# A decoder layer with routed experts on one core: statistics in the attention loop one batch a unit, the first feed-forward's second product by features, identity products before the loops, and a shorter routing tail

### Which function is being tuned?

```
x1 = norm(x + attn(x)),  attn: ln -> q,k,v (16 heads of 8) -> relu + 0.001 ->
     num = qp @ (kp.T v), den = qp @ sum(kp) -> att @ wo = attn_out; add1 = attn_out + x
     h = gelu(ln2(add1) @ w1 + b1);  out2 = gelu(h @ w2 + b2);  attn(x) = out2 + add1
x2 = norm(x1 + cross(x1, ctx)):  q,k normalised per head, rope on q, softmax(q k) v, @ out_w
h  = int(x2[:, 0] + x2[:, 1]) mod 8;  experts h and h + 1 (mod 8), each with weight 1/2
y  = norm(x2 + sum of relu(x2 @ W1e + b1e) @ W2e + b2e)
```

### What does the change do?

- `AHEAD` is 2: a block is announced when two more are issued, and SP reads three row numbers instead of five before its first load.
- K and V of a batch are one product of 256 columns; ScalarE's copy of V now waits for VectorE's copy of K. KP x V and the sum of KP are one product of 129 columns (V1 has a column of ones).
- `ffn2` gives features in the rows: four products of 512 columns, the bias in the Gelu, and a new `ffn_rows` transposes the result after the Gelu; `first_sum` reads it from PSUM. queries and rotate stand behind ffn2 and before `ffn_rows`.
- Identity products are added: 7 and 11 in the first attention's output, 5 in the feed-forward, 3, 3, 3 and 14 in the tail.
- In the loop the statistics of groups 0 and 1 are one batch a unit (`row_stats`), `inv_std_x2` of groups 0 and 1 comes three units later, `ranks(0)` and `place(0)` four units later, and the four scatters of group 0 wait for units 49, 51, 53 and 55 instead of 45, 47, 49 and 51 (counted from 0).
- `experts` on VectorE works on two columns of x1 + cross and needs neither normalised rows nor `whole_parts`; GpSimd normalises group 2, VectorE group 3 after its counting. The running sum of slots is one product and one reduction.

```diff
-AHEAD = 4
+AHEAD = 2
...
-            row = slot_rows(0, AHEAD + 1)
+            row = slot_rows(0, 3)
             sp.wait_ge(s_pad, 16)
             sp.wait_ge(s_sort, 16 * B)
             sp.wait_ge(s_sc, 4 * B)
             for n in range(SLOTS + 1):
-                at = row[n] if n <= AHEAD else slot_rows(n, n + 1)[0]
+                at = row[n] if n < 3 else slot_rows(n, n + 1)[0]
...
-                for i in range(2):
-                    for j in range(GB):
-                        last = mm(ps[:, 4 + 2 * (g % 2) + i, j * P:(j + 1) * P],
-                                  blk(LNT, g * GB + j), (WK, WV)[i], start=True, stop=True)
-                    last.then_inc(s_kv, 1)
+                for j in range(GB):
+                    last = mm(ps[:, 4 + 2 * (g % 2) + j // 2, (j % 2) * 2 * P:(j % 2 + 1) * 2 * P],
+                              blk(LNT, g * GB + j), WKV, start=True, stop=True)
+                last.then_inc(s_kv, 1)
...
-                    mm(ps[:, g % 2, j * P:(j + 1) * P], blk(KP, b), blk(V, b), start=True, stop=True)
-                    last = mm(ps[:, 2 + g % 2, j:j + 1], blk(KP, b), K["ones"][:, 0:1], start=True, stop=True)
+                    last = mm(ps[:, 2 * (g % 2) + j // 2, (j % 2) * 2 * P:(j % 2) * 2 * P + P + 1], blk(KP, b), V1[:, b, :], start=True, stop=True)
...
+                    keep_clock(7, 4)
                     variances(0, 2)
             pe.wait_ge(s_attTs, G)
+            keep_clock(11, 4)
...
-                    pe.wait_ge(s_g2, g - 1)
-                for j in range(GB):
-                    o = ps[:, 2 + g % 2, j * P:(j + 1) * P]
-                    for c in range(NF):
-                        mm(o, HT[g % 2][:, c, j * P:(j + 1) * P], W2[:, c, :], start=(c == 0), stop=False)
-                    last = mm(o, K["row0"], rows[:, 0, :], start=False, stop=True)
-                    if j == 1 and g == 1:
-                        queries(0)
-                    if j == 1 and g == 2:
-                        pe.wait_ge(s_t2, 1)
-                        queries(1)
-                    if j == 2 and g == 3:
-                        rotate(1)
+                    pe.wait_ge(s_y, g - 1)
+                for c in range(NF):
+                    last = mm(ps[:, 2 + g % 2, :], W2[:, c, :], HT[g % 2][:, c, :], start=(c == 0), stop=(c == NF - 1))
                 last.then_inc(s_f2, 1)
+            def ffn_rows(g):
+                pe.wait_ge(s_g2, g + 1)
+                transposes(2 + g % 2, LNT, g, s_yT)
...
+                    keep_clock(5, 1)
                     x1_T(0)
                 if g == 3:
                     rotate(0)
...
                     x1_T(1)
                 if g >= 1:
                     ffn2(g - 1)
+                if g == 2:
+                    queries(0)
+                if g == 3:
+                    pe.wait_ge(s_t2, 1)
+                    queries(1)
+                if g == 4:
+                    rotate(1)
+                if g >= 1:
+                    ffn_rows(g - 1)
...
-                    if b == 2 * GB + 3:
+                    if b == 3 * GB:
...
-                if u == 4 * (2 * GB + 2) + 2:
+                if u == 4 * (2 * GB + 3) + 2:
...
+            pe.wait_ge(s_max, 4 * B)
+            keep_clock(3, 0)
             results_T(B - 1)
+            keep_clock(3, 0)
             rows_T(G - 1)
+            keep_clock(3, 0)
             project(G - 1)
             pe.wait_ge(s_ranked, G - 2)
             ranks(G - 2)
+            keep_clock(14, 0)
...
-                act.wait_ge(s_kv, 2 * g + 2)
-                nc.scalar.copy(V[:, cs(g)], ps[:, 5 + 2 * (g % 2), :]).then_inc(s_v, 1)
+                act.wait_ge(s_kp, g + 1)
+                nc.scalar.copy(V1[:, g * GB:(g + 1) * GB, 0:P].rearrange("p (n j) e -> p n j e", n=2), kv_rows(g)[:, :, :, 1, :]).then_inc(s_v, 1)
...
+            def gelu_rows(g):
+                act.wait_ge(s_f2, g + 1)
+                A(LNT[:, cs(g)], ps[:, 2 + g % 2, :], ACT.Gelu, bias=B2C).then_inc(s_g2, 1)
...
-                if g >= 1:
-                    act.wait_ge(s_f2, g)
-                    A(LNT[:, cs(g - 1)], ps[:, 2 + (g - 1) % 2, :], ACT.Gelu).then_inc(s_g2, 1)
+                if g == 1 or g == G:
+                    gelu_rows(g - 1)
...
-                if r == 2 and b > GB and b % GB == 3:
-                    inv_std_x2(b // GB - 1)
+                if r == 1 and b >= 2 * GB and b % GB == 0:
+                    inv_std_x2(b // GB - 2)
+                if u == 4 * (3 * GB + 3) + 2:
+                    inv_std_x2(2)
...
-                dve.wait_ge(s_g2, g + 1)
+                dve.wait_ge(s_yT, g + 1)
                 dve.wait_ge(s_2x, g + 1)
-                tt(LNT[:, cs(g)], LNT[:, cs(g)], X[:, cs(g)], ALU.add).then_inc(s_y, 1)
+                tt(LNT[:, cs(g)], ps[:, 2 + g % 2, :], X[:, cs(g)], ALU.add).then_inc(s_y, 1)
...
+            def row_stats(g, j):
+                b = g * GB + j
+                nc.vector.bn_stats(st[:, b, :], blk(N, b)).then_inc(s_st, 1)
+                n_st[0] += 1
+                if j == GB - 1:
+                    dve.wait_ge(s_st, n_st[0])
+                    for b in range(g * GB, (g + 1) * GB):
+                        last = nc.vector.bn_aggr(mv[:, 3, b, :], st[:, b, :])
+                    last.then_inc(s_y2, 1)
...
-            def whole_parts(g):
...
+                SUM, WHOLE = (rt[:, n, bs] for n in range(2))
+                dve.wait_ge(s_ers, g + 1)
+                step(tt(two[:, :, :], rows_of(N, g)[:, :, 0:2], mv[:, 3, bs, 0:1].to_broadcast([P, GB, 2]), ALU.subtract))
+                step(tt(two[:, :, :], two[:, :, :], rstd[:, 3, bs][:, :, None].to_broadcast([P, GB, 2]), ALU.mult))
+                step(tt(SUM, two[:, :, 0], two[:, :, 1], ALU.add))
+                step(tt(above[:, :, :], SUM[:, :, None].to_broadcast([P, GB, 2 * BOUND]),
+                        whole_at[:, None, :].to_broadcast([P, GB, 2 * BOUND]), ALU.is_ge))
+                step(nc.vector.tensor_reduce(WHOLE, above[:, :, :], AX.X, ALU.add))
+                step(tt(above[:, :, :].rearrange("p b (e m) -> p b e m", e=NE),
+                        WHOLE[:, :, None, None].to_broadcast([P, GB, NE, 2 * BOUND // NE]),
+                        same_expert[:, None, :, :].to_broadcast([P, GB, NE, 2 * BOUND // NE]), ALU.is_equal))
+                step(nc.vector.tensor_reduce(OH[:, bs, :], above[:, :, :].rearrange("p b (e m) -> p b e m", e=NE), AX.X, ALU.add))
 
...
-                if r == 0 and b > GB and b % GB == 3:
-                    mean_var(lambda b: blk(N, b), 3, b // GB - 1, s_y2)
-                if u == 4 * (3 * GB + 3) + 3:
-                    normalise_x2(2)
-                if u == 4 * (2 * GB + 3):
+                if b > GB and b % GB == 3 and b < 3 * GB:
+                    row_stats(b // GB - 1, r)
+                if u == 4 * (3 * GB + 3):
+                    mean_var(lambda b: blk(N, b), 3, 2, s_y2)
+                if u == 4 * 3 * GB:
                     place(0)
             place(1)
...
-            whole_parts(2)
...
             place(G - 2)
-            normalise_x2(G - 1)
-            whole_parts(G - 1)
             experts(G - 1)
             count_experts(G - 1)
+            normalise_x2(G - 1)
             place(G - 1)
...
+            step(tt(summed[:, :, :], cnt[:, 0, :][:, None, :].to_broadcast([P, NE, NE]), up_to, ALU.mult))
+            step(nc.vector.tensor_reduce(first[:, 1:NE + 1], summed[:, :, :], AX.X, ALU.add))
...
-                pool.wait_ge(s_x2 if g < 2 else s_x2v, g % 2 + 1)
+                pool.wait_ge(s_x2 if g < G - 1 else s_x2v, g + 1 if g < G - 1 else 1)
                 for b in range(g * GB, (g + 1) * GB):
                     if g == 0:
-                        pool.wait_ge(s_sc, 46 + 2 * b)
+                        pool.wait_ge(s_sc, 50 + 2 * b)
...
+            normalise_rows(2)
             scatter(2)
             scatter(3)
```

More of the change, by code:

```diff
@@ L85, in constants @@
     small[:, 224:224 + SLOTS + 1] = P * np.arange(1, SLOTS + 2)[None, :]
+    k = np.arange(1, BOUND + 1, dtype=np.float32)
+    small[:, 256:256 + 2 * BOUND] = np.concatenate([k, np.nextafter(-k, np.float32(0))])[None, :]
+    small[:, 288:320] = (np.arange(NE)[:, None] + NE * np.arange(2 * BOUND // NE)[None, :]).reshape(1, -1)
+    small[:, 320:320 + NE * NE] = (np.arange(NE)[None, :] <= np.arange(NE)[:, None]).reshape(1, -1)
     return np.ascontiguousarray(np.concatenate([mats[n].astype(np.float32) for n in CONSTS] + [small], 1))
@@ L147, in decoder_layer @@
         slot_end = C[:, len(CONSTS) * P + 224:len(CONSTS) * P + 224 + SLOTS + 1]
+        whole_at = C[:, len(CONSTS) * P + 256:len(CONSTS) * P + 256 + 2 * BOUND]
+        same_expert = C[:, len(CONSTS) * P + 288:len(CONSTS) * P + 320].rearrange("p (e m) -> p e m", e=NE)
+        up_to = C[:, len(CONSTS) * P + 320:len(CONSTS) * P + 320 + NE * NE].rearrange("p (e k) -> p e k", e=NE)
         WA = sb("WA", [P, 4, P])
-        WQ, WK, WV, WO = (WA[:, n, :] for n in range(4))
```

(16 more changed lines are left out.)

61 lines of the change are left out of this document (22 added, 39 removed).

### What did one profiled run look like?

The page is one execution under the profiler, slowest core; times in us unless marked ns, Lnnn a source line. Parts: engine busy times, 40 slices in busy tenths (PEclk is TensorE's granted clock), DMA queues, the critical chain, the costliest instruction groups (busy, mean ns, idle before and its releaser), DMA issues.

```text
span 333.6 us, 7470 instructions
## 1 busy us (share of the span) xinstructions
PE 267.9 (80%) x2423; PEld 204.0 (61%) x2423; DVE 183.0 (55%) x655; ACT 152.5 (46%) x375; POOL 114.0 (34%) x186
## 2 busy tenths in 40 slices
PE   0798967578969988778989899971189999999980
PEld 0587847353755865444555545651179999999980
DVE  3741464761214468687877840457625666666660
ACT  2233215346578765286767555412024444444440
POOL 4000004710422432454417166044403444333441
PEclk9999999779979999999999955555579999999996
DMA  7902003810799655439740010050032200000000
GB/s 211 289 6 65 1 2 94 176 13 3 163 219 215 217 101 133 58 98 233 133 117 5 3 35 1 2 158 33 32 75 65 71 26 24 16 18 12 3 17 16
DMA packets 26642, 26.37 MB, mean 79 GB/s; under 512 B 2895, under 2 KB 23120, under 8 KB 26610
## 3 DMA queue, kind: packets, MB, share of 16 engines
q1 hardware_dynamic: 24996, 23.16, 29.3%
q0 software_dynamic: 1328, 2.75, 2.4%
q10 hardware_dynamic: 288, 0.07, 0.1%
HBM read 16.85 MB, written 9.29 MB: 78 GB/s over the span
## 4 chain that ended last, share of the span: by engine, by line
PE 61%; DVE 16%; ACT 10%; issue 5%; DMA 2%; POOL 2%; SPq 1%; DVEq 1%; ACTq 1%; POOLq 0%
PE ps L806 10%; PE ps L795 9%; PE ps L680 5%; PE ps L658 5%; PE ps L563 4%; PE ps L388 3%; PE ps L419 2%; DVE M L1161 2%; DVE st L1034 2%; PE ps L696 2%; PE ps L718 2%; PE ps L460 2%; DVE N L1046 2%; PE ps L800 1%; PE ps L413 1%
## 5 line engine op out<-in xcount | busy, mean ns | idle before, releaser
L978 ACT ACTIVATE CTX<-ps 128x512 f32<-128x512 f32 x64 | 37.7, 601 | 30.6 <-PE ps L658 24.5
L1161 DVE TENSOR_REDUCE M<-ps 128x4 f32<-128x512 f32 x64 | 42.9, 686 | 15.3 <-PE ps L623 15.0
L1017 ACT ACTIVATE KPK<-ps,EB 128x128 f32<-128x128 f32 x80 | 24.7, 360 | 37.1 <-PE ps L795 35.2
L795 PE MATMUL ps<-QPK,EW 128*128 x320 | 39.1, 275 | 0.4 <-ACT QPK L1002 0.4
L806 PE MATMUL ps<-EW,KPK 128*128 128x128 f32 x320 | 39.5, 276 | 0.0
L1496 POOL DMA_INDIRECT out_dram<-ADD,tok_u x21 | 21.0, 1001 | 50.3 <-DVE ADD L1330 50.3
L795 PEld LDWEIGHTS ps<-QPK,EW 128*128 128x128 f32 x320 | 37.4, 192 | 0.8 <-issue 0.8
L806 PEld LDWEIGHTS ps<-EW,KPK 128*128 128x128 f32 x320 | 37.2, 191 | 0.0
L658 PE MATMUL ps<-QPK,KPK 49*128 49x128 bf16 x256 | 28.6, 239 | 4.2 <-ACT CTX L978 2.7
L658 PEld LDWEIGHTS ps<-QPK,KPK 49*128 49x128 bf16 x256 | 16.3, 102 | 18.9 <-issue 14.6
L1475 POOL DMA_INDIRECT sorted_scratch<-KVS,posu x16 | 15.6, 977 | 29.7 <-issue 12.6
(11 more groups left out here) (219 smaller groups left out, 547.3 us busy)
## 6 DMA issues: line engine op xcount, KB each, us to landing
k_packed_scratch<-PART SPq DMA_DIRECT2D x24, 128.0 KB, 2.4
KPK<-k_packed_scratch SPq DMA_DIRECT2D x8, 384.0 KB, 6.8
q_packed_scratch<-PART SPq DMA_DIRECT2D x24, 128.0 KB, 2.5
QPK<-q_packed_scratch SPq DMA_DIRECT2D x8, 384.0 KB, 5.7
EW<-in_eW_dram SPq DMA_DIRECT2D x1, 2048.0 KB, 13.8
KPK<-sorted_scratch SPq DMA_DIRECT2D x24, 66.0 KB, 1.8
X<-in_x_dram SPq DMA_DIRECT2D x4, 256.0 KB, 4.6
C<-in_constants_dram SPq DMA_DIRECT2D x1, 640.0 KB, 6.1
```

What stands on the lines that cost most here:

```text
L795: last = mm(ps[:, c // 2, (c % 2) * P:(c % 2 + 1) * P], EW1[:, e, (c % NF) * P:(c % NF + 1) * P], XST[:, bass.ds(t * P, P)], start=True, s ...
L978: A(EXPS[:, u % 4, :], ps[:, 2 + u % 2, :], ACT.Exp).then_inc(s_exp, 1)
L1017: last = A(HE[:, c, :], ps[:, k, (c % 2) * P:(c % 2 + 1) * P], ACT.Relu, bias=EB1[:, h, c:c + 1])
L1161: nc.vector.tensor_reduce(M[:, b % RING, c:c + 4], bank_rows(u % 2), AX.X, ALU.max).then_inc(s_max, 1)
```

### How long did it take before?

| | |
|---|---|
| three runs | 335.0, 336.15, 336.81 us; median 336.15 us |
| the profiled execution | 335.52 us, of which the span from first to last instruction is 333.6 us |
| mean granted clock | 0.894 |
| TensorE busy | 267.9 us (80%) |
| VectorE, ScalarE, GpSimd busy | 183.0 (55%), 152.5 (46%), 114.0 us (34%) |
| stages, us from the span's start | first attention to 72, feed-forward to 124, maxima ahead to 140, loop 140 to 218, routing tail to 245, slots to 322, end to 333.6 |

### What happened to the run time?

Faster: a run takes 3.8% less time than it did.

The changed kernel takes 323.61 us (median of four runs, 322.96 to 335.39), the kernel before on the same chip 336.48 (four runs, 335.0 to 337.03). It is faster: the ratio is 0.962, 95% interval 0.957 to 0.967. The forecast was 321.5, with a range of 316.5 to 328.5. The profiled run took 324.2 us, with a span of 322.4. The run of 335.39 showed a lower granted clock (0.890 against 0.943 to 0.949) and is left out of the ratio; the experiments show that such runs belong to the subject.

The account below looks back on a forecast made before the run. TensorE's waits and its clock, at half from 191.5 to 246 us, were taken as the bound. Terms -1.9 - 2.0 - 2.0 - 5.6 - 1.7 - 1.1 = -14.3 from 335.5 gave 321.2 profiled; forecast 321.5, range 316.5 to 328.5.

Parts of the forecast that it names:

- signs of being wrong: The prediction is wrong if the clock falls at another place, or ffn_rows holds TensorE over 1 us a pass.
- First attention: KP x V and its single column as one product, less a new wait for the K copy: -1.9 us.
- Identity products, 57 to 72 us: Seven and eleven products fill waits in the first attention's output; at full clock later work shortens: -2.0 us.
- the clock dips anyway: Bound of the term for identity products at 57 to 72 us: the filling then gains 0.
- Feed-forward: Four 512-column products a pass, gain limited by the pack of queries: -2.0 us, bounds -2.7 and -1.0.
- Loop: Split statistics hide under the maxima and the clock stays full until unit 55 or later: -5.6 us.
- the piece of 1.9 us that preceded the fall is gone: Loop: argument against the clock falling as before, since VectorE's one-piece statistics, aggregation and place(0) are split up.
- GpSimd binds behind unit 55 and TensorE stands some 4 us: Loop end: GpSimd needs 11.1 us from unit 55 before ranks(1); TensorE waits and the clock falls again.
- Tail: Routing tail from ranks(1): shorter experts(3) and scan, eight scatters without a gap: -1.7 us, bounds 0 and -3.6.
- Before the slots: VectorE's register loads move behind its first copy, so TensorE no longer waits for the second slot copy: -1.1 us.
- (a): Rival: the loop's clock falls as before or at unit 52; loop gains 2.0 instead of 5.6, 325 us; chance 0.29.

Follow-up runs that it names:

- j: Changed kernel plus ten identity products before the first scores, the experts' second weights loaded after unit 56, and group 1 routed before group 0's scatters: 320.57 to 336.57 us.
- b: Kernel before with only the split statistics and the later ranks(0), place(0), standard deviations and scatters: 331.72 to 336.52 us, ratio 0.997.
- c: Changed kernel without the 7 and 11 identity products in the first attention's output: 324.02 to 337.68 us.
- a: Changed kernel with the statistics of groups 0 and 1 again in one piece of four, place(0) staying late: 322.41 to 329.7 us.
- g: Changed kernel with the second feed-forward layer by rows again and the queries inside the pass: 319.69 to 338.1 us.
- d: Changed kernel plus ten identity products in the wait for packed queries before the first maxima products: 327.86 to 330.12 us.
- f: Changed kernel with GpSimd normalising and routing group 1 before it scatters group 0: 324.06 to 335.16 us.
- h: Kernel d, with the first half of the experts' second weights loaded only after unit 56: 318.91 to 330.27 us.
- e: Changed kernel without the 3 + 3 + 3 + 14 identity products behind the loop: 323.05 to 330.14 us.
- k: Kernel h plus eight identity products before maxima products 8 and 9 and 24 in the loop, TensorE's wait for the exponential moved: 323.88 to 325.42 us.
- l: Kernel k with six identity products in the loop instead of 24: 320.12 to 322.08 us, median 321.26.
- i: Changed kernel with only the first half of the experts' second weights loaded after unit 56: 317.76 to 330.67 us, ratio 0.955.

### Why was the prediction right, and where it was wrong?

The time was within 2.1 us of the forecast; profiled run against profiled run, 324.2 against 321.2, it was 3.0 off. Four of the six terms held in size (first attention, feed-forward, loop, before the slots). The cause given for the largest did not, and that its size came out is in part luck: in the changed kernel's profiled run the clock did not fall in the loop, while one of its four runs took 335.39 us. One of the prediction's own signs of being wrong did appear: the clock fell at other places, at 67.2 and 121.9 us. The other did not: TensorE's longest wait in front of the new transposes was 0.78 us.

- **First attention**, -1.9: measured -1.9 (the second keys product at 40.8 instead of 42.7). Right, with two small errors that cancel: the long product costs 0.24, not 0.22, so twelve save 2.5 us and not 2.7; and the products start 0.5 us later behind the copies, not 0.7.
- **Identity products, 57 to 72 us**, -2.0: in the profiled run +0.8, that is, later. The half-clock stretch was not removed but moved, to 67.2 to 74.1, and variances(0, 3) starts at 74.93, 1.1 earlier than before, of which 1.9 was the first attention's. From variances(0, 2) to variances(0, 3) the kernel before took 14.7 us and the changed one 15.5. Of eleven profiles with these products nine have no such stretch and take 13.2 to 13.3, 1.4 less than before; the changed kernel's own and j's have it. Without the products (before, b, c) all three have half clock somewhere here, but c, with its short stretch, takes 13.5 us. So the products themselves are worth some 0.3 us by this comparison, not 2. The failed step was "if the clock stays full" as a yes or no; the bound of 0, "the clock dips anyway", was too kind, since the work behind the products then runs at half clock. The waits do not tell the two cases apart: a waits 0.85, 0.37, 0.37 and 0.37 us in front of the transposes and keeps its clock, the changed kernel waits 0.86, 0.37 and 0.37 and loses it.
- **Feed-forward**, -2.0: measured -2.05 (first maxima products 3.2 earlier, less the 1.1 from before it). The size is right, its parts are not the forecast ones: g, with the layer by rows and the rest of the change, is 0.8 slower up to this point than the changed kernel. The other 1.25 of the 2.05 comes with the clock, which before was at half from 95.4 to 98.8 us, behind a wait of 2.65 us, and is full there in g and in the changed kernel. The pack of queries binds, as said. What was mis-sized is the dip behind it: 0.5 was allowed, but the clock was at half from 121.9 to 128.7, and from the first maxima products to unit 0 it took 1.8 us more than before (17.2, before 15.4; d, at full clock, takes 14.6).
- **Loop**, -5.6: unit 0 to ranks(1) became 5.4 shorter. The sum is right, the reason is not. At full clock four statistics in one piece cost little: a takes 17.4 us from unit 29 to 45 and 6.7 from 45 to 51, the changed kernel 17.1 and 6.5. So the split's own share is about 0.5, where I had 0.7 and part of 1.5. Some 0.7 more comes from moving place(0) and ranks(0): unit 45 to 46 took 2.2 us before, while the clock was still full, and takes 1.5 in a and in the changed kernel. The rest, over 4 us, is that the clock did not fall in this run. My step "the piece of 1.9 us that preceded the fall is gone" took what came before the fall for its cause. a has four statistics in one piece and no fall in its profile; c, d, f, g, h and j have the split and the later place(0), and their profiles show the fall, between 142.9 and 165.5. A piece with place(0) behind it, as before, was not put back into the changed kernel. But the kernel before, which has it, also ran in 327.9 to 331 us on two chips, in five runs with clocks of 0.918 to 0.941.
- **GpSimd binds behind unit 55 and TensorE stands some 4 us**: 3.61 us, then half clock from 207.2. Right, 11.1 us forecast from unit 55, 10.8 measured.
- **Tail**, -1.7: measured -2.8 (last landing 23.1 us after ranks(1), before 25.9). The scatters come without a gap, but for one of 1.13 us; the clock was full from 214.0 to 224.3, which I had at nothing. e gives these products some 0.6 of it; where the remaining 0.5 comes from was not tried.
- **Before the slots**, -1.1: measured -1.4.

Of the rivals, (a) was the one to weigh higher as a matter of runs: the changed kernel once in four, and its relatives without added products in the loop (a, c, d, f to j) in 26 of 38 runs, had a mean clock under 0.94, and these took 324 to 338 us. The Trainium skill (TensorE: Matmul & The Clock Gate, Part 1: The HAM clock gate) says that idleness throttles and sustained activity releases. The first half agrees with the traces as far as they go: each fall followed waits, and k and l, with the waits filled, show none before unit 62 in their profiles and a mean clock of 0.954 to 0.967 in twelve runs. The second does not cover 167 to 177 us of d: TensorE was busy 10 of 10 us at 0.50.

What stays open is what makes the clock fall in one execution and not in the next. Two patterns stand in the profiles, and both are few cases. Four profiles waited 1.4 to 1.8 us for a row of maxima (c, d, g, j), and in all four the clock fell right behind; five waited 0.4 to 1.0 us for one (the changed kernel, a, b, e, i) and kept it there. Six profiles waited for the packed queries with nothing to fill the time: in those with 2.5 to 2.8 us (the changed kernel, c, i) the clock fell behind it, in those with 2.2 to 2.3 (a, e, f) it did not. Other places follow no such order: i waited 1.8 us at 132 to 134 and kept its clock, f and h waited 1.8 there and had a stretch of 3.4 us at half. Also not tried is how much of the loss of the kernel before lies in which wait. And h, i and k, l ran on different chips, k and l also have TensorE's wait for the exponential at another place, and the kernel before had a spread of 20 us on the last chip: that the filled waits hold the clock fits all twelve runs of k and l, but one pair on one chip that differs in nothing else was not run.

### What carries over to other kernels?

Where the granted clock moves within a kernel, one profile is one draw: take the clock of every run before a stage is explained, and compare stages at equal clock. Look for TensorE's waits everywhere (here those of 1.0 us and more), not only at the place where the clock fell this time. A few identity products into a bank that is overwritten next, in front of the waiting instruction, cost little there (l's loop took 64.8 us, i's 64.2), and the two kernels that had them everywhere had runs 1.5 and 2.0 us apart. Where they stand on the path they cost nearly their full length (24 products of 0.22 us, 4.6 us), so put them only where a wait was seen.

### What the chip showed that I had not expected

A clock once lost in the loop came back by itself: after 17 us in g, 20 in j, 24 in d, 31 in f and h and 44 in c; the earlier trace rows had made it look as if this kind of work could not bring it back. And a 4 KB DMA took 1.4 to 1.8 us of TensorE's time. In d it was issued 2.3 us before TensorE needed it and let it go on 3.9 us after its issue, while the DMA engines were full with packed queries and 1 MB of weights. In c, g and j the packed queries alone were in their way; that they are the reason is argued from the busy DMA engines, since no kernel ran without them.
